# A macaron transformer block on Trainium2: the beginning of the first FFN in steps ordered by their inputs

## The chip, the core and the metric

The kernel runs on one core of a Trainium2 chip. The time is that of the device for one execution, in microseconds (us); lower is better. The trace is of one profiled execution and counts from the span's start. The engines are TensorE (PE; PEld is its weight load), VectorE (DVE), ScalarE (ACT), GpSimd (POOL) and SyncE (SP), which here issues transfers only.

## The reference

x is 1024 tokens by 256, in f32. Six blocks are added to it in turn: a ternary FFN (halved), attention with 16 heads, the same FFN again, a mixture of 16 experts (halved), a Mamba block, the experts again. Each block takes the layernorm of x. What matters here is the first FFN:

```
def absmean_quant(w):                       # of w1 (1024 x 256) and w2 (256 x 1024)
    scale = mean(abs(w))
    return sign(w) * (abs(w) >= 0.7 * scale)
n = (x - mean(x)) / sqrt(var(x) + 1e-5)     # per token
h = gelu(n @ w1_q.T + b1)
x = x + 0.5 * (h @ w2_q.T + b2)
```

## The kernel before

The function `steps` (L431) writes one list of named steps for the whole program. The program of each engine walks this list in order and, at each step that concerns it, waits for the semaphores that it needs, issues its instructions and signals. No planner moves anything: on each engine the order of the list is the order of the instructions, and an engine that waits holds back all that follows on it.

Tokens are handled in two chunks (ch 0 and 1) of 512, four tiles of 128 partitions each. Products take values split into two parts that TensorE can multiply fast: a high part (a rounding copy) and a low part (what is left).

The list begins as follows.
- `load`: SyncE issues the loads of w1, x's first half, the constants, w2, x's second half and two masks (L775 to L780); then, behind the second weight's quantisation, it clears the scatter buffer GX in device memory (L783).
- `abs 0`, for w1, runs over four engines. ScalarE writes the absolute values and their sum per partition (L1321; the absolute values themselves are not used). TensorE multiplies that sum by a matrix of ones, which spreads the total to all partitions (L919). VectorE then works four instructions: the threshold (L1528), its negative (L1530), the comparison `tm = w <= -threshold` over 2048 elements per partition (L1532), and the quantisation `(w >= threshold) - tm` into W1Q (L1534). GpSimd sets its constants at this step (L1943 to L1947).
- The layernorm of chunk 0, from `norm_steps(0, 0)`: `stat` twice (VectorE, mean and variance of two tiles each, L1558 and L1560), `rstd` (GpSimd adds epsilon and raises to the power -0.5, L1956 and L1960), `nrm` twice (VectorE, two tiles each, L1571), `tr` (TensorE, eight transposes, L511), `xn` twice (ScalarE copies the high part, L1328; VectorE subtracts it for the low part, L1578).
- `abs 1`: the same as `abs 0` for w2, into W2Q.
- `const`: VectorE casts three constants (L1537 to L1540); GpSimd halves the bias b2 (L1950), after its `rstd`.

Then the FFN: `xb` (GpSimd adds the halved bias to x, L1967, once the chunk is normalised), eight `up` steps per chunk (TensorE four matmuls by W1Q at L507, ScalarE gelu at L1338, VectorE splits the result at L1517 and L1519) and eight `down` steps (matmuls by W2Q at L507), with the layernorm of the next chunk in between. The projections' weights of the attention are loaded by SyncE behind `const` (L786) and split at L1341 (ScalarE) and L1596 (VectorE). The waits before TensorE's `up` are the low part of x and W1Q, and before its first `down` the split of h and W2Q.

Of the kernel before, what the change touches and what calls it, by code (L numbers as in the profile page):

```python
# [10 lines left out]
ALU = mybir.AluOpType  # L11
# [93 lines left out]
def norm_steps(s, ch):  # L105
    yield [("stat", s, ch, 0)]
    yield [("stat", s, ch, 1)]
    yield [("rstd", s, ch)]
    yield [("nrm", s, ch, 0)]
    yield [("nrm", s, ch, 1)]  # L110
    if (s, ch) == (5, 0):
        for k in range(2):
            yield [("tr1", s, ch, k), ("xn", s, ch, k)]
        return
    yield [("tr", s, ch)]
    yield [("xn", s, ch, 0)]
    yield [("xn", s, ch, 1)]


def ffn_steps(u):  # L120
    s = 2 * u
    if u:
        yield from norm_steps(s, 0)
    aside = iter([[("qld",)], [("wq",)], [("wo",)]]) if u == 0 else iter(())
    for ch in range(NCH):
        after = norm_steps(s, 1) if ch == 0 else norm_steps(s + 1, 0)
        yield [("xb", u, ch)]
        for f in range(8):
            yield [("up", u, ch, f)]
            yield next(after, [])  # L130
            if ch:
                yield next(aside, [])
            if f > 1:
                yield [("down", u, ch, f - 2)]
        yield [("down", u, ch, 6), ("down", u, ch, 7), ("xadd", u, ch)]
# [152 lines left out]
def moe_steps(u):  # L288
    s = 3 + 2 * u
    yield [("mld", u)]  # L290
    later = norm_steps(s, 1)
    yield [("route", u, 0)]
    for x in later:
        yield x
    yield [("top", u, 0)]
    yield [("route", u, 1), ("top", u, 1), ("rank", u), ("wsp", u)]
    yield [("sgu", u, 0, 0), ("pos", u), ("scat", u), ("wts", u)]
    yield [("sgu", u, 0, 1), ("smid", u, 0, 0), ("sgu", u, 1, 0), ("smid", u, 0, 1), ("sdn", u, 0, 0)]
    yield [("sgu", u, 1, 1), ("smid", u, 1, 0), ("sdn", u, 0, 1), ("smid", u, 1, 1), ("sdn", u, 1, 0), ("sdn", u, 1, 1)]
    yield [("sadd", u), ("fetch", u, 0), ("fetch", u, 1)]  # L300
    aside = iter([[x] for k in range(len(MW)) for x in (("mwl", k), ("mws", k))]) if u == 0 else iter(())
    n = len(PAIRS)
    for i in range(n + 3):
        if i < n:
            yield [("e1", u, i)]
            b = PAIRS[i][1]
            gi = (b - 1) // WB
            if (b % WB == 0 or b == NB) and gi + 2 < len(GROUPS):
                yield [("fetch", u, gi + 2)]
        if 0 <= i - 1 < n:  # L310
            yield [("e2", u, i - 1)]
        if 0 <= i - 2 < n:
            yield [("e3", u, i - 2)]
        if 0 <= i - 3 < n:
            yield [("e4", u, i - 3)]
            b = PAIRS[i - 3][1]
            if b % WB == 0 or b == NB:
                yield [("store", u, (b - 1) // WB)]
        yield next(aside, [])
    after = norm_steps(4, 0)  # L320
    for t in range(NT):
        yield [("comb", u, t)]
        if u == 0 and t >= TC:
            yield next(after)
    if u == 0:
        yield from after
        yield from norm_steps(4, 1)
# [96 lines left out]
def mamba_steps():  # L424
    yield [("An",)]
    yield from weave((chain(enter_steps(0), dt_alone()), 1), (chain(([] for _ in range(8)), enter_steps(1)), 1))
    yield from state_steps((dt_side(1), leave_side()))
    yield [("wld",), ("mol",)]


def steps():  # L431
    out = [("load",), ("abs", 0)]
    out += [x for seg in norm_steps(0, 0) for x in seg]
    out += [("abs", 1), ("const",)]
    for part in (ffn_steps(0), attention_steps(), [[("late",)]], ffn_steps(1), moe_steps(0), mamba_steps(), moe_steps(1)):
        for seg in part:
            out += seg
    return out + [("out",)]


def build(nc, d):
    plan = steps()

    args = {}
# [3 lines left out]
    def of(name, *more):  # L448

        return [k + (m,) for k in args[name] for m in more] if more else args[name]  # L450

    ctx = ExitStack()
    with ctx:
        def sb(name, shape, dt):
            return ctx.enter_context(nc.sbuf_tensor(name, shape, dt))

        def sig(name, keys, step=1):
            return Sig(ctx.enter_context(nc.semaphore(name)), keys, step)

        def own(name):  # L460
            return Own(ctx.enter_context(nc.semaphore(name)))

        pe, act, dve, pool, sp = nc.tensor, nc.scalar, nc.vector, nc.gpsimd, nc.sync
# [5 lines left out]
        W1Q = sb("W1Q", [P, 2, FF], R)  # L469
        W2Q = sb("W2Q", [P, 8, D], R)  # L470
# [6 lines left out]
        SM = sb("SM", [P, 320], F)  # L477
# [3 lines left out]
        FA = early.enter_context(nc.sbuf_tensor("FA", [P, NFA], F))  # L481
# [14 lines left out]
        def bank(i):  # L496
            return PS[:, i, :]
# [16 lines left out]
        d_own, a_own, p_own = own("s_dve_own"), own("s_act_own"), own("s_pool_own")  # L514
# [3 lines left out]
        pset = sig("s_pool_set", [("ones",), ("minus",), ("none",), ("mhalf",), ("zero",), ("b2h",)])  # L518
        gz = sig("s_gx_zero", [()], 16)
        asum = sig("s_abs", of("abs"))  # L520
        qsum = sig("s_abs_sum", of("abs"))
        wq = sig("s_wquant", of("abs"))
        con = sig("s_const", [()])
        var = sig("s_var", of("rstd"))
        rstd = sig("s_rstd", of("rstd"))
# [354 lines left out]
        def tensor_program():  # L880
# [30 lines left out]

            regs = {}
            for x, *a in plan:
                if x == "abs":
                    i, = a
                    if i == 0:
                        pe.wait_ge(*pset.at("ones"))
# [2 lines left out]
                elif x == "tr":  # L920
                    s, ch = a
                    if (s, ch) == (0, 0):
                        pe.wait_ge(*ldc.at())
                    if (s, ch) == (1, 1):
                        pr = claim_pair(x, s, ch)
                        out = [pr[:, 0, :], pr[:, 1, :]]
                    elif (s, ch) in ((4, 0), (4, 1), (3, 1), (5, 1)):
                        out = [bank(4 + 2 * (ch or s == 3)), bank(5 + 2 * (ch or s == 3))]
                    else:
                        out = [bank(6), bank(7)]  # L930
# [14 lines left out]
                elif x == "tr1":  # L945
                    s, ch, k = a
# [28 lines left out]
                elif x == "pj":  # L975
                    ch, w, u = a
# [9 lines left out]
                elif x == "vj":  # L986
# [3 lines left out]
                    for v in range(2):  # L990
                        i = 2 * n + v
# [9 lines left out]
                elif x in ("diag", "off"):  # L1001
                    ch, g, i, *h0 = a
                    bk = claim_pair(x, *a)
                    w = (ch * TC + i) * P
# [65 lines left out]
                elif x == "oproj":  # L1070
                    ch, i = a
# [6 lines left out]
                elif x == "route":  # L1078
                    u, ch = a
                    s = 3 + 2 * u  # L1080
# [18 lines left out]
                elif x == "sgu":  # L1099
# [13 lines left out]
                    w = WS[n]  # L1113
# [105 lines left out]
                elif x == "tru":  # L1219
                    ch, i = a  # L1220
# [47 lines left out]
                elif x == "mo":  # L1268
                    _, i = a
# [244 lines left out]
        def vector_program():  # L1514
# [4 lines left out]
                return dve.tensor_tensor(lo, src, hi.bitcast(F), ALU.subtract)  # L1519

            for x, *a in plan:
                if x == "abs":
                    i, = a
                    Q = (W1Q, W2Q)[i]
                    w, tm = FA[:, 4096 * i:4096 * i + 2048], FA[:, 4096 * i + 2048:4096 * i + 4096]
                    s = SM[:, i * 4:i * 4 + 4]
                    dve.wait_ge(*qsum.at(i))
# [2 lines left out]
                    dve.tensor_scalar(s[:, 2:3], s[:, 1:2], -1.0, None, ALU.mult).then_inc(*d_own.inc())  # L1530
                    dve.wait_ge(*d_own.at())
                    dve.tensor_scalar(tm, w, s[:, 2:3], None, ALU.is_le).then_inc(*d_own.inc())  # L1532
                    dve.wait_ge(*d_own.at())
                    dve.scalar_tensor_tensor(Q[:, :, :].rearrange("p a b -> p (a b)"), w, s[:, 1:2], tm, ALU.is_ge, ALU.subtract).then_inc(*wq.inc(i))  # L1534
                elif x == "const":
                    dve.wait_ge(*ldc.at())
                    dve.tensor_copy(HOT[:, :], cst("hot"))  # L1537
# [3 lines left out]
                elif x == "stat":  # L1541
                    s, ch, j = a
# [20 lines left out]
                elif x == "nrm":  # L1563
                    s, ch, j = a
# [8 lines left out]
                elif x == "xn":  # L1573
                    s, ch, k = a
# [22 lines left out]
                elif x == "rp1":  # L1597
                    ch, w, u = a
# [71 lines left out]
                elif x == "oproj":  # L1670
                    ch, i = a
# [116 lines left out]
                elif x == "e3":  # L1788
                    u, pi = a
                    w = (PAIRS[pi][1] - PAIRS[pi][0]) * P  # L1790
# [4 lines left out]
                elif x == "e4" and a[1] % 2 == 0:  # L1795
                    u, pi = a
                    o, w = (PAIRS[pi][0] % WB) * D, (PAIRS[pi][1] - PAIRS[pi][0]) * D
# [36 lines left out]
                elif x == "conv":  # L1834
                    ch, w = a
# [49 lines left out]
                elif x == "scan":  # L1885
                    ch, n, m = a
                    k = scd.no[ch, n, m] - 1
                    i = 16 * m + n
# [40 lines left out]
                elif x == "mox":  # L1929
                    _, i = a  # L1930
# [99 lines left out]

        sync_program()
        tensor_program()
        scalar_program()
        vector_program()
        gpsimd_program()

# [81 lines left out]
```

## Time and profile before

| | |
|---|---|
| median of 3 runs | 984.59 us (979.93 to 988.1) |
| the profiled execution | 983.99 us, its span 982.7 us |
| mean granted TensorE clock | 0.845 |
| TensorE busy (matmul) | 725.0 us, 74% of the span |
| VectorE busy | 600.3 us, 61% |
| ScalarE busy | 370.2 us, 38% |
| GpSimd busy | 313.8 us, 32% |
| transfers | 61.52 MB, mean 63 GB/s |

The busy shares are means over stages that have different limits: TensorE is busy 74% of the whole, but 9.56 of the first 30 us. The beginning has to be read from its own stretch of the timeline. In a row of the timeline the first number is the start, the second the time from the start of the first instruction to the end of the last of the xN merged ones; what stands in brackets is the idle time of that engine just before, and the instruction whose signal ended it. The granted clock is a share of TensorE's full 2.4 GHz.

### The profile page before, as it was taken

Reading aid. Unit: us, or ns where it says so; the run is one execution under the profiler, and the core shown is the slowest. Engines: PE = TensorE matmul, PEld = TensorE weight load, DVE = VectorE, ACT = ScalarE, POOL = GpSimd, SP = SyncE. Lnnn points to the kernel's source line nnn. Section 1 sums busy time; section 2 is a strip of 40 time slices with the busy share of each in tenths; the row PEclk is TensorE's granted clock in tenths of the full one; section 3 lists DMA queues with packets and bytes.
Section 4 is the critical chain, followed back from the end, with each engine's and each line's share of the span. In section 5 each row is a group of like instructions: output and inputs, shape, how many; then the busy total and the mean of one; then the engine's idle time right before and its main releaser. Section 6 shows DMA issues by size and latency. Waiting matters only on the chain. (4 is left out here: it accounts for less than half of the span.)

```text
span 982.7 us, 11038 instructions
## 1 busy us (share of the span) xinstructions
PE 725.0 (74%) x3706; PEld 497.1 (51%) x3706; DVE 600.3 (61%) x1012; ACT 370.2 (38%) x753; POOL 313.8 (32%) x370
## 2 busy tenths in 40 slices
PE   2974787788997796689329577699678898676970
PEld 1763544344432686578217344365345454565860
DVE  4974454665730585544357776698878998672323
ACT  3411044335663232033105645666443554121320
POOL 2142122201111210600330044468645677133005
PEclk9997677679986796989759879799989999767995
DMA  4858033020000601255310000000032000013434
GB/s 161 276 58 121 13 51 51 1 34 2 1 1 1 257 1 34 85 188 177 107 38 0 1 0 1 0 1 1 2 153 104 1 0 1 33 36 116 150 118 128
DMA packets 36104, 61.52 MB, mean 63 GB/s; under 512 B 7266, under 2 KB 27106, under 8 KB 34482
## 3 DMA queue, kind: packets, MB, share of 16 engines
q1 hardware_dynamic: 32978, 52.43, 18.9%
q0 software_dynamic: 3072, 8.39, 2.8%
q8 instruction: 31, 0.51, 0.2%
q14 instruction: 23, 0.19, 0.1%
HBM read 35.32 MB, written 17.43 MB: 54 GB/s over the span
## 5 line engine op out<-in xcount | busy, mean ns | idle before, releaser
L1267 PE MATMUL PS<-FB,C 128*128 128x512 f32 x256 | 136.2, 632 | 5.2 <-DVE FB L1915 4.9
L1362 ACT ACTIVATE FA<-PS 128x512 f32<-128x512 f32 (+3 forms) x192 | 80.3, 498 | 71.5 <-PE PS L1038 70.9
L2029 POOL TENSOR_TENSOR FB<-FB,RBF 128x512 f32<-128x512 f32 x51 | 65.9, 1291 | 86.1 <-DVE FB L1906 86.1
L511 PE MATMUL PS<-C,FB 128*128 128x128 f32 x250 | 44.8, 303 | 57.0 <-DVE FB L1571 38.3
L1992 POOL TENSOR_SCALAR_AFFINE_SELECT FA<-FA 128x128 f32<-128x128 f32 x128 | 36.3, 294 | 132.9 <-ACT FA L1362 130.9
L1639 DVE TENSOR_REDUCE FA<-PS 128x2 f32<-128x1024 f32 (+2 forms) x64 | 67.4, 1085 | 12.0 <-PE PS L1017 11.7
L2010 POOL DMA_INDIRECT FB<-GY,FB x32 | 30.6, 955 | 134.1 <-DMA GY<-FB 125.0
L1038 PE MATMUL PS<-RA 64*128 64x512 f32 (+3 forms) x192 | 64.5, 490 | 7.8 <-ACT FA L1362 6.2
L511 PEld LDWEIGHTS PS<-C,FB 128*128 128x128 f32 x250 | 35.4, 157 | 68.7 <-DVE FB L1571 39.5
L1161 PE MATMUL PS<-WE,FB 128*128 x248 | 61.3, 391 | 0.0
L1267 PEld LDWEIGHTS PS<-FB,C 128*128 128x128 f32 x256 | 47.3, 203 | 25.5 <-issue 13.0
L2020 POOL TENSOR_TENSOR FB<-WE,FB 128x512 f32<-128x512 f32 x32 | 43.4, 1355 | 47.8 <-ACT FB L1469 47.8
L1787 DVE TENSOR_TENSOR FB<-FB,PS 128x256 f32<-128x256 f32 (+1 forms) x32 | 13.2, 412 | 70.7 <-ACT FB L1400 70.5
L1038 PEld LDWEIGHTS PS<-RA 64*128 64x128 f32 x192 | 31.5, 224 | 45.9 <-ACT FA L1362 28.3
L507 PE MATMUL PS<-XN,RB 128*128 128x512 f32 x192 | 52.4, 435 | 1.9 <-DVE RB L1519 1.9
L1017 PE MATMUL PS<-RA 64*128 64x128 f32 (+3 forms) x288 | 48.6, 381 | 4.9 <-DVE FA L1639 2.7
L1328 ACT ACTIVATE XN<-PS 128x512 fp32r<-128x512 f32 x24 | 13.5, 593 | 97.9 <-PE PS L511 97.9
L1052 PE MATMUL PS<-FA 128*32 128x512 f32 (+3 forms) x384 | 48.2, 609 | 1.7 <-POOL FA L1992 1.7
L1161 PEld LDWEIGHTS PS<-WE,FB 128*128 128x128 f32 x248 | 46.4, 197 | 6.0 <-issue 0.6
L1256 PEld LDWEIGHTS PS<-RBF,WE 128*128 128x128 f32 x256 | 35.7, 205 | 24.9 <-issue 12.4
L507 PEld LDWEIGHTS PS<-XN,RB 128*128 128x128 f32 x192 | 40.3, 213 | 12.2 <-DVE RB L1519 2.8
L2001 POOL DMA_INDIRECT GX<-FB x32 | 31.7, 992 | 44.4 <-DVE FB L1732 35.2
(260 smaller groups left out, 1635.7 us busy)
## 6 DMA issues: line engine op xcount, KB each, us to landing
WE<-in_wr SPq DMA_DIRECT2D x8, 1536.0 KB, 11.4
FB<-GX SPq DMA_DIRECT2D x14, 512.0 KB, 4.7
GY<-FB SPq DMA_DIRECT2D x14, 512.0 KB, 3.2
RA<-RA SPq DMA_DIRECT2D x48, 128.0 KB, 4.8
GX<-FA SPq DMA_DIRECT2D x1, 3968.0 KB, 13.9
FA<-in_w SPq DMA_DIRECT2D x2, 1024.0 KB, 7.1
FA<-in_qkvo SPq DMA_DIRECT2D x1, 1536.0 KB, 18.8
FB<-in_we SPq DMA_DIRECT2D x4, 384.0 KB, 3.8
```

Of the source, the lines that this page charges most:

```text
L507: last = pe.matmul(out, a, b, start=start and i == 0, stop=stop and i == len(pairs) - 1, skip_group_check=skip)
L511: return pe.matmul(out, in_, ident, start=True, stop=True, is_transpose=True)
L1017: return pe.matmul(out, QT[r, 2 * g + hh // 2, ii * P:ii * P + P], KT[r, 2 * g + hh // 2, c0:c1], start=start, stop=stop, skip_group_check ...
L1038: pe.matmul(bk[:, c0:CH], KT[r, 2 * g + hh // 2, kt * P:kt * P + P], QT[r, 2 * g + hh // 2, c0:CH], start=True, stop=True).then_inc(*scs.i ...
L1052: t = pe.matmul(bank(7)[32 * hh:32 * hh + 32, c0:CH], V[:, kt, (4 * g + hh) * 32:(4 * g + hh) * 32 + 32], PT[(first_of + hh) % 12][:, c0:C ...
L1161: m = pe.matmul(bk[:, o:o + D], xt[:, o + k * P:o + k * P + P], WE[:, bass.ds(v + k * 256, 256)], start=k == 0, stop=k == 1)
L1267: pe.matmul(bank(m), ident, shc[k % 4], start=n == 0, stop=n == DN - 1).then_inc(*yad.inc(ch, n, m))
L1362: act.activation(PT[n % 12][:, c0:], bank(4 + ring_no[(x, *a)] % 3)[:, c0:], ACT.Exp, scale=0.25).then_inc(*exd.inc(*a))
L1639: r = dve.reduce_max(N3[c0 // CH][:, i, h:h + 2 * hpb].rearrange("p (h b) -> p b h", b=2), bk[:, :, 0:hpb * n].rearrange("p b (h n) -> p b ...
L1992: pool.affine_select(out=dd, in_=dd, compare_op=ALU.is_ge, fill=0.0, base=0, pattern=[[1, P]], channel_multiplier=-1).then_inc(*sel.inc(*a))
L2020: pool.tensor_tensor(sbb[k % 2], uu[ch][:, m, :], bs[(stb.no[ch, n] - 1) % 2], ALU.mult).then_inc(*bmd.inc(ch, n, m))
L2029: pool.tensor_tensor(shc[k % 4], sh[k % 5], Cs[(stc.no[ch, n] - 1) % 2], ALU.mult).then_inc(*cma.inc(ch, n, m))
```

## The change

The list begins in another order. The steps `abs 0` and `abs 1` keep ScalarE's part and GpSimd's constants alone. TensorE's product with the ones becomes the step `sum`; VectorE's threshold, its negative and the comparison become the step `cut`; the quantisation becomes the step `quant`. VectorE's order goes from (weight 1; statistics; normalisation; low part; weight 2; constants) to (statistics; cut 0; normalisation; quantisation 0; low part; cut 1; quantisation 1; constants). ScalarE takes w2's absolute values ahead of the two copies of x's high part. TensorE's and GpSimd's orders stay as they were, and so does SyncE's: what waited for the end of `abs` now waits for the end of `quant`.

```
 def steps():
-    out = [("load",), ("abs", 0)]
-    out += [x for seg in norm_steps(0, 0) for x in seg]
-    out += [("abs", 1), ("const",)]
+    stat0, stat1, rstd, nrm0, nrm1, tr, xn0, xn1 = (seg[0] for seg in norm_steps(0, 0))
+    out = [("load",), ("abs", 0), stat0, stat1, ("sum", 0), rstd, ("cut", 0), ("abs", 1), nrm0, nrm1, tr, ("quant", 0), xn0, xn1,
+           ("sum", 1), ("cut", 1), ("quant", 1), ("const",)]
...
-        qsum = sig("s_abs_sum", of("abs"))
-        wq = sig("s_wquant", of("abs"))
+        qsum = sig("s_abs_sum", of("sum"))
+        wq = sig("s_wquant", of("quant"))
...
             for x, *a in plan:          # TensorE
-                if x == "abs":
+                if x == "sum":
...
             for x, *a in plan:          # VectorE
-                if x == "abs":
+                if x == "cut":
...
                     dve.tensor_scalar(tm, w, s[:, 2:3], None, ALU.is_le).then_inc(*d_own.inc())
-                    dve.wait_ge(*d_own.at())
-                    dve.scalar_tensor_tensor(Q[:, :, :].rearrange("p a b -> p (a b)"), w, s[:, 1:2], tm, ALU.is_ge, ALU.subtract).then_inc(*wq.inc(i))
+                    cut_own = d_own.at()
+                elif x == "quant":
+                    i, = a
+                    Q = (W1Q, W2Q)[i]
+                    w, tm = FA[:, 4096 * i:4096 * i + 2048], FA[:, 4096 * i + 2048:4096 * i + 4096]
+                    dve.wait_ge(*cut_own)
+                    dve.scalar_tensor_tensor(Q[:, :, :].rearrange("p a b -> p (a b)"), w, SM[:, i * 4 + 1:i * 4 + 2], tm, ALU.is_ge, ALU.subtract).then_inc(*wq.inc(i))
```

## Rows read from the trace of the kernel before

**Rows 1.** One stretch: length, busy us of PE PEld DVE ACT POOL, clock, DMA share.
```profile
30.00:40.00 10.00, 9.18 (x58) 7.53 (x57) 9.54 (x19) 3.24 (x5) 4.27 (x3) 1.00 1.06 333
```


**Rows 2.** SyncE's timeline, its issues with us to landing, an idle stretch.
```profile
1.25 0.41 SPq L776 DMA_DIRECT2D X<-in_x  x1
2.17 0.70 SPq L778 DMA_DIRECT2D FA<-in_w  x1
...
X<-in_x SPq DMA_DIRECT2D x1, 512.0 KB, 6.3
...
FA<-in_w SPq DMA_DIRECT2D x1, 1024.0 KB, 9.4
...
13.60:26.70 13.10, 6.66 (x21) 5.38 (x22) 7.80 (x16) 5.42 (x7) 4.51 (x4) 1.00 0.00 0
```

**Rows 3.** Timeline of the first 28 us, all engines: start, duration, what.
```profile
5.55 1.91 ACT L1321 ACTIVATE FA<-FA 128x2048 f32<-128x2048 f32 x1 [3.48 <-DMA FA<-in_w]
...
8.29 0.16 DVE L1528 TENSOR_SCALAR SM<-PS 128x1 f32<-128x1 f32 x1 [8.29 <-PE PS L919]
...
12.27 0.42 DVE L1558 BATCH_NORM_STATS2 FA<-X 128x6 f32<-128x256 f32 x1
...
14.30 0.18 DVE L1560 BATCH_NORM_AGGREGATE FA<-FA 128x2 f32<-128x6 f32 x1
...
14.89 1.05 POOL L1960 TENSOR_TENSOR FA<-FA,SM 128x4 f32<-128x4 f32 x1
15.97 1.71 DVE L1571 TENSOR_SCALAR FA<-X,FA 128x256 f32<-128x256 f32 x4 [1.49 <-POOL FA L1960]
...
17.77 2.35 POOL L1967 TENSOR_TENSOR X<-X,SM 128x1024 f32<-128x1024 f32 x1 [0.87 <-DVE FA L1571]
18.96 1.09 ACT L1328 ACTIVATE XN<-PS 128x512 fp32r<-128x512 f32 x2 [11.40 <-PE PS L511]
19.59 1.29 DVE L1578 TENSOR_TENSOR XN<-PS,XN 128x512 fp32r<-128x512 f32 x2 [1.90 <-ACT XN L1328]
19.93 1.91 ACT L1321 ACTIVATE FA<-FA 128x2048 f32<-128x2048 f32 x1
...
22.43 4.88 PE L507 MATMUL PS<-XN,W1Q 128*128 128x512 f32 x12
22.61 0.16 DVE L1528 TENSOR_SCALAR SM<-PS 128x1 f32<-128x1 f32 x1 [1.73 <-PE PS L919]
...
22.99 1.29 DVE L1532 TENSOR_SCALAR FA<-FA,SM 128x2048 f32<-128x2048 f32 x1
24.31 2.35 DVE L1534 SCALAR_TENSOR_TENSOR W2Q<-FA,SM 128x2048 fp32r<-128x2048 f32 x1
...
27.07 0.42 DVE L1517 CAST RA<-FA 128x512 fp32r<-128x512 f32 x1
```

**Rows 4.** Timeline from 31 to 39 us, VectorE and GpSimd.
```profile
31.76 0.69 DVE L1519 TENSOR_TENSOR RA<-FA,RA 128x512 fp32r<-128x512 f32 x1
31.89 1.46 POOL L1960 TENSOR_TENSOR FA<-FA,SM 128x4 f32<-128x4 f32 x1
32.37 0.42 DVE L1517 CAST RA<-FA 128x512 fp32r<-128x512 f32 x1
...
35.95 2.50 POOL L1967 TENSOR_TENSOR X<-X,SM 128x1024 f32<-128x1024 f32 x1 [2.60 <-DVE FA L1571]
...
36.23 2.76 DVE L1519 TENSOR_TENSOR RA<-FA,RA 128x512 fp32r<-128x512 f32 x1
```

**Rows 5.** SyncE's load of the projections, its landing, and ScalarE taking it up.
```profile
27.19 7.48 SPq L786 DMA_DIRECT2D FA<-in_qkvo  x1
...
FA<-in_qkvo SPq DMA_DIRECT2D x1, 1536.0 KB, 18.8
...
46.00 2.76 ACT L1341 ACTIVATE RA<-FA 128x3072 fp32r<-128x3072 f32 x1
```

**Rows 6.** Busy us from 100 to 225 us, columns as in rows 1.
```profile
100.00:225.00 125.00, 101.09 (x570) 58.26 (x568) 70.00 (x93) 43.47 (x99) 23.78 (x70) 0.72 0.19 28
```

More of the change, by code:

```diff
@@ L1521, in vector_program @@
             for x, *a in plan:
-                if x == "abs":
+                if x == "cut":
                     i, = a
-                    Q = (W1Q, W2Q)[i]
                     w, tm = FA[:, 4096 * i:4096 * i + 2048], FA[:, 4096 * i + 2048:4096 * i + 4096]
```

## The prediction

> **What bounds the kernel now.** I began with the busy time of each engine in stretches, to see whether a shift in the beginning can reach the end. From 30 to 40 us VectorE is busy 9.54 of 10 us [rows 1]; it takes each gelu result apart for TensorE, so whatever time it reaches that work earlier, the stage can take. Then the timeline of the first 28 us, read for the idle time in front of VectorE's instructions [rows 3]. VectorE does nothing before 8.29 (it waits for the sum of the first weight), then 1.49 for GpSimd's power, 1.90 for ScalarE's copy of the transposed x, 1.73 for the sum of the second weight. Between these waits it works without a break, and at 27.07 it reaches the first split of the FFN, from which on it has a backlog: the 12 matmuls of the first three "up" steps ended at 22.43 + 4.88 = 27.31. So the beginning is VectorE's own work plus four waits, and the question is how many of them are filled.
>
> The loads, from the issues and landings [rows 2]: x's first half is there at 1.25 + 6.3 = 7.55, W2 at 2.17 + 9.4 = 11.57, and from 13.60 to 26.70 the transfer engines are idle, so everything loaded is in by 13.60.
>
> **The change, part by part.** No arithmetic is added or removed; all durations stay, and I lay them out again in the new order [rows 3].
>
> *Statistics first.* They start when x has landed, 7.55, plus the 0.05 that ScalarE also took after its landing: 7.60. They took 12.27 to 14.48, so 2.21: until 9.81. The first weight's sum is awaited at 8.29 and is hidden under them.
>
> *Cut 0* (threshold, its negative, comparison). From the threshold's first instruction to the comparison 22.99 - 22.61 = 0.38, the comparison 1.29: 10.20 to 11.49. GpSimd's power meanwhile would start 14.89 - 14.48 = 0.41 after the statistics: 10.22, beside the comparison. This meeting is not in the old trace. Nearest are a power that met a two-input VectorE subtraction: that one ended at 31.76 + 0.69 = 32.45, and the power took 1.46 instead of 1.05, until 33.35, so 0.90 behind it [rows 4]. A GpSimd operation is thus held until VectorE's large one is over. Applied: 11.49 + 0.90 = 12.39, normalisation at 12.42. Free of it, the normalisation starts at 11.49, right behind the comparison. I take 12.42, because the comparison is due 0.02 ahead; both ends stay.
>
> A rule speaks for the same delay even where the power is first. The row shows a cast of 0.42 at 32.37 that ran in full while that power was in progress [rows 4]. The Trainium skill, page "SBUF — State Buffer", section "Who interferes with whom", says that issue order decides, and that the one that starts first keeps the port pair shared by VectorE and GpSimd for its whole instruction. By that, a power that is first would push the comparison to 11.27, and the gain below would be about 4.0; by the row, a power that is first delays nothing, and it would be 5.1. The sum does not need this, since it takes the other order.
>
> *Normalisation* 1.71: 12.42 to 14.13. GpSimd's halved bias still runs beside it, as before. *Transposes and copies to the high part*: the first copy began 18.96 - 15.97 = 2.99 after the normalisation's start, both are over 4.08 after it: 15.41 to 16.50. ScalarE now has the second weight's absolute values ahead of these copies: from 11.57 for 1.91 and a short read of the accumulator, until about 13.7. It stands in order there, with 1.7 of room; were W2 to land later than 13.3, the copies would be late by as much.
>
> *Quantisation 0* fills the wait for the copies: 14.13 + 2.35 = 16.48. GpSimd's addition of the bias to x starts 0.09 after the normalisation, 14.22, and both read two operands from SBUF. Again the old order has no such meeting. Nearest: such an addition at 35.95 for 2.50, during which a VectorE subtraction begun at 36.23 took 2.76 instead of 0.69 [rows 4]; whoever is second waits. VectorE is first by 0.09 here, so the addition waits until 16.48 and lasts to about 18.85. If the addition gets in first, quantisation 0 is pushed to 16.57, by 2.4: the other end.
>
> *Subtractions for the low part* 1.29: 16.48 to 17.77. They read one operand from PSUM, and before they ran beside the same addition at full speed (19.59, with the addition on from 17.77 to 20.12). *Sum 1* on TensorE comes after the transposes, by 17.1, and has waited for nothing; VectorE does not notice it.
>
> *Cut 1*: its comparison would start at 17.77 + 0.38 = 18.15, but it reads and writes SBUF while the addition still runs until 18.85: it starts there (0.7 lost; nothing if the two don't collide). From comparison to the end of quantisation 1 it was 24.31 + 2.35 - 22.99 = 3.67, to 22.52, and the casts of the constants put the first split 0.41 behind: 22.93. Before 27.07: **4.1 us earlier**. Without any collision the same steps give 21.31 (5.8), with the addition ahead of quantisation 0 they give 24.68 (2.4).
>
> *TensorE's first matmuls* no longer wait for sum 1: they start at 17.8 and, at the old 4.88, are through by 22.7, before VectorE's first split: covered, though by 0.2 only for all twelve; the first split needs just the first four of them, so it is this that has room. If quantisation 1 came much earlier, these matmuls would be late next. *SyncE's queue* is moved too: clearing the scatter buffer, the projections' load, the rope's load and the pads behind them wait for quantisation 1 and the constants, and so go 4.1 earlier with them. The projections' load was issued at 27.19 and landed 18.8 later, at 45.99; ScalarE takes it up at 46.00 [rows 5]. It depends on the same instruction as the rest, so it moves along. No other transfer is in the way, the loads being in by 13.60.
>
> Everything behind 27.07 depends on these two heads, so I forecast the whole program 4.1 us shorter: 983.99 - 4.1 = **979.9 us**. The profiled execution is 0.6 below the median of the three runs, 984.59, which spread from 979.93 to 988.1. A measurement of this kernel tells about 1% (9.8 us) from no change, so this is inside it.
>
> **Rivals.**
> (a) *The addition takes the pair first* and quantisation 0 waits: gain 2.4, 981.6. For it: 0.09 us is little, and the held subtraction shows what it costs [rows 4]. Against: VectorE goes from the normalisation to the quantisation in order, GpSimd first needs the signal.
> (b) *The gain is swallowed on the way*: 984.0. It would need a transfer that doesn't move with quantisation 1. The projections' load is taken up on its landing [rows 5]; if its landing hung on something else, ScalarE and then VectorE would wait the 4.1 out there. Against: the queue issues it only behind quantisation 1.
> (c) *Slower*: TensorE's clock. From 100 to 225 us the granted clock is 0.72 and TensorE busy 101.09 of 125 us [rows 6]: a mean between the two levels (1.2 and 2.4 GHz, which are 0.5 and 1.0), so it swings. A shift of 4 us changes how the gaps fall. If the mean there goes to 0.66, these matmuls take 101.09 x (0.72/0.66 - 1) = 9.2 longer: 989.1. It makes the kernel slower than 984.59 once the clock there is below 0.688. For it: three runs of one program differ by 8.2 us. Against: behind 27.07 every gap stays as long as it was, since all move together.
> (d) *The same clock the other way*: 0.76 gives 101.09 x (1 - 0.72/0.76) = 5.3 off: 974.6.
> That the edit does not do what it says I rule out: the order of each engine's program comes straight from the list of steps.
>
> **How the numbers follow.** Forecast (gains from 5.8, without collisions, to 4.1) 0.57; (a) 0.13; (b) 0.08; (c) 0.10; (d) 0.12. Range 974 to 987: down to (d), and up past (a) and (b) by the 3.5 that the highest run of before stands over its median; most of (c) and part of (d) stay outside, under 0.2 together. Faster by over 1% means under 974.7: half of (d), and as much again from the forecast where a run falls 4.7 low, as the lowest run of before did: 0.13. Slower by over 1% means over 994.4, a clock of 0.63 by (c): 0.04. The rest, 0.83.
>
> **What would show it.** In the changed profile: statistics at 7.6; the power 1.0 or over 2 us long; the normalisation at 11.5 or 12.4; quantisation 0 of 2.35 (else (a)) with the addition behind it lasting over 4; cut 1's comparison of 1.29 or up to 2; the first up matmul near 17.8; the first split near 22.9; the projections' load taken up near 41.9. If the split is early and the end is not, compare the granted clock from 96 to 221 us with 0.72. A second weight landing after 13.3, or a normalisation later than 12.6, would make my sum wrong.

## The result and the profile after

The changed kernel takes 981.49 us (median of 20 runs, 974.7 to 983.56) against 985.68 us (20 runs, 979.93 to 988.46): 4.19 us less. The ratio is 0.9954, with a 95% interval from 0.9935 to 0.9973, which is a gain of 2.7 to 6.4 us. The forecast was 979.9 from a profiled execution of 983.99, 4.1 less. The gain is clear of noise and under 1%. The profiled execution took 981.75, 2.24 less than that of before: part of its gain was lost late, as told below.

The beginning of the changed kernel, from its timeline (start, duration, engine, line, what; idle time before it and its releaser in brackets). It answers to [rows 3]:

```profile
7.56 0.43 DVE L1562 BATCH_NORM_STATS2 FA<-X 128x6 f32<-128x256 f32 x1 [7.56 <-DMA X<-in_x]
...
9.60 0.18 DVE L1564 BATCH_NORM_AGGREGATE FA<-FA 128x2 f32<-128x6 f32 x1
...
10.05 1.29 DVE L1531 TENSOR_SCALAR FA<-FA,SM 128x2048 f32<-128x2048 f32 x1
10.19 2.06 POOL L1964 TENSOR_TENSOR FA<-FA,SM 128x4 f32<-128x4 f32 x1
11.57 1.91 ACT L1321 ACTIVATE FA<-FA 128x2048 f32<-128x2048 f32 x1 [3.94 <-DMA FA<-in_w]
12.28 1.71 DVE L1575 TENSOR_SCALAR FA<-X,FA 128x256 f32<-128x256 f32 x4 [0.95 <-POOL FA L1964]
...
13.91 2.34 DVE L1538 SCALAR_TENSOR_TENSOR W1Q<-FA,SM 128x2048 fp32r<-128x2048 f32 x1
14.07 4.39 POOL L1971 TENSOR_TENSOR X<-X,SM 128x1024 f32<-128x1024 f32 x1 [0.87 <-DVE FA L1575]
...
15.26 1.09 ACT L1328 ACTIVATE XN<-PS 128x512 fp32r<-128x512 f32 x2 [1.68 <-PE PS L511]
16.18 1.28 DVE L1582 TENSOR_TENSOR XN<-PS,XN 128x512 fp32r<-128x512 f32 x2
...
17.51 5.11 PE L507 MATMUL PS<-XN,W1Q 128*128 128x512 f32 x12 [1.85 <-DVE XN L1582]
...
17.74 1.81 DVE L1531 TENSOR_SCALAR FA<-FA,SM 128x2048 f32<-128x2048 f32 x1
19.59 2.35 DVE L1538 SCALAR_TENSOR_TENSOR W2Q<-FA,SM 128x2048 fp32r<-128x2048 f32 x1
...
22.35 0.42 DVE L1517 CAST RA<-FA 128x512 fp32r<-128x512 f32 x1
...
41.30 2.77 ACT L1341 ACTIVATE RA<-FA 128x3072 fp32r<-128x3072 f32 x1
```

Read VectorE's brackets first. The old waits of 1.90 and 1.73 us are gone, and the first one ends at 7.56 instead of 8.29. Of the 1.49 for GpSimd's power, ahead of the normalisation, 0.95 is left. The two other lines to see are GpSimd's: its power lasts 2.06 (1.05 before) with VectorE's comparison beside it, and its addition 4.39 (2.35 before) with quantisation 0 beside it. The second comparison takes 1.81 instead of 1.29. The first split, at 27.07 before, stands at 22.35: **4.72 earlier**. The projections' load, taken up at 46.00 before [rows 5], is taken up at 41.30, 4.70 earlier.

### The profile page after: what moved, and what is told of

The parts are those of the page before. It is cut to its first block and busy times, and to the rows that moved or that the text cites. A ratio compares the mean times of both kernels' runs of the same rounds, so it can differ in the third digit from the quotient of the medians.

```text
span 980.5 us, 11038 instructions
## 1 busy us (share of the span) xinstructions
PE 726.6 (74%) x3706; PEld 498.8 (51%) x3706; DVE 600.8 (61%) x1012; ACT 370.5 (38%) x753; POOL 317.3 (32%) x370
```

## The experiments

For each run, four landmarks show where its time was won or lost: VectorE's first split, the last addition of the first FFN to x (the DVE line that adds the `down` product), GpSimd's layernorm operation at the start of the second expert block (855.77 before), and the span. All are starts from the timelines in us; behind each stands the difference from the profile of before. Each row is one execution. Where the statistics come first they start when x has landed, between 7.39 and 7.71, and the split varies with that.

| kernel | first split | end of first FFN | second expert block | span |
|---|---|---|---|---|
| before | 27.07 | 66.47 | 855.77 | 982.7 |
| changed | 22.35 (-4.72) | 61.75 (-4.72) | 852.64 (-3.13) | 980.5 |
| again | 22.45 (-4.62) | 61.86 (-4.61) | 852.05 (-3.72) | 978.5 |
| after_timed | 22.27 (-4.80) | 63.19 (-3.28) | 853.76 (-2.01) | 981.1 |
| p_stat | 24.74 (-2.33) | 65.70 (-0.77) | 856.60 (+0.83) | 984.2 |
| p_abs1 | 25.24 (-1.83) | 64.62 (-1.85) | 856.10 (+0.33) | 983.5 |
| p_quant | 24.67 (-2.40) | 65.58 (-0.89) | 856.50 (+0.73) | 983.8 |
| no_bias | 21.79 (-5.28) | 61.22 (-5.25) | 852.64 (-3.13) | 980.0 |
| bias_first | 24.42 (-2.65) | 65.42 (-1.05) | 856.16 (+0.39) | 983.6 |
| pow_ahead | 21.78 (-5.29) | 61.17 (-5.30) | 852.22 (-3.55) | 979.7 |
| bias_split | 22.31 (-4.76) | 63.25 (-3.22) | 852.39 (-3.38) | 979.0 |
| p_stat_fill | 24.62 (-2.45) | 64.00 (-2.47) | 855.70 (-0.07) | 983.2 |
| fill_all | 22.10 (-4.97) | 63.01 (-3.46) | 853.36 (-2.41) | 979.3 |

**The theory**: the gain is the sum of VectorE's filled waits, less what the two meetings with GpSimd cost, and everything behind the first split moves with it. **The rivals**: the gain needs the whole order and no part brings any; the meetings cost nothing or something else stretches VectorE; a clock or a transfer takes the gain back further on.

**One part at a time.** The old order with one move each, written in the list of steps:

```
p_stat:  load, abs 0, stat0, stat1, sum 0, rstd, cut 0, quant 0, nrm, tr, xn, abs 1, sum 1, cut 1, quant 1
p_abs1:  load, abs 0, sum 0, cut 0, quant 0, stat0, stat1, rstd, abs 1, nrm, tr, xn, sum 1, cut 1, quant 1
p_quant: load, abs 0, sum 0, cut 0, stat0, stat1, rstd, nrm, tr, quant 0, xn, abs 1, sum 1, cut 1, quant 1
```

> The old order with the statistics of x alone moved to the front. Theory of filled waits: VectorE starts at 7.56, comparison and quantisation 0 lie over GpSimd's power (itself stretched to about 2 by the comparison), normalisation at 13.75 instead of 15.97, the rest as before: first split at 24.85 (before 27.07), 25.7 if the power is also held through the quantisation. Rival, that only the total order brings the gain: split not below 26.3, which is the 0.7 of the earlier start.

> The old order with ScalarE's absolute values of the second weight alone moved ahead of the copies of x's high part. Theory of filled waits: the 1.73 that VectorE waited for the second sum go, nothing else changes, first split at 25.3, first up matmul near 20.9 instead of 22.43. Rival: ScalarE, in order, starts the copies late and the wait moves there: first copy later than 18.96, split not below 26.5.

> The old order with quantisation 0 alone moved behind the normalisation. Theory of filled waits: the wait of 1.90 for the copies is filled, statistics at 9.97, normalisation at 13.7, GpSimd's addition held by the quantisation (over 4 us long) but over before the second comparison: split at 24.8. Rival, that the addition takes the port pair first: quantisation 0 takes over 4 us and the split is at 26 or later.

Measured: splits at 24.74, 25.24 and 24.67, each within 0.13 of the theory's number. In p_stat and p_abs1 the timeline of VectorE shows the wait that each took away and the ones that it left:

```profile
13.77 1.59 DVE L1575 TENSOR_SCALAR FA<-X,FA 128x256 f32<-128x256 f32 x4
...
17.26 1.29 DVE L1582 TENSOR_TENSOR XN<-PS,XN 128x512 fp32r<-128x512 f32 x2 [1.90 <-ACT XN L1328]
...
20.28 0.16 DVE L1527 TENSOR_SCALAR SM<-PS 128x1 f32<-128x1 f32 x1 [1.73 <-PE PS L919]
```

```profile
15.97 1.71 DVE L1575 TENSOR_SCALAR FA<-X,FA 128x256 f32<-128x256 f32 x4 [1.49 <-POOL FA L1964]
...
19.59 1.29 DVE L1582 TENSOR_TENSOR XN<-PS,XN 128x512 fp32r<-128x512 f32 x2 [1.90 <-ACT XN L1328]
...
20.79 0.15 DVE L1527 TENSOR_SCALAR SM<-PS 128x1 f32<-128x1 f32 x1
```

p_stat (first fence) has no wait ahead of the normalisation and keeps the 1.90 and the 1.73; p_abs1 (second) keeps the 1.49 and the 1.90 and has none for the second sum. No part needs the others. They don't add up, though: 2.33 + 1.83 + 2.40 = 6.56, the whole order 4.72. In p_stat quantisation 0 still covers the power, and in p_quant the comparison does not meet it; all together, 0.95 of the power lies open again, and the second comparison comes so early that it runs into the addition, for 0.52. Besides, p_quant shortens the wait for the second sum by 0.27 (to 1.46), which the gain of p_abs1 already holds.

**The meetings with GpSimd.** Three edits of the changed kernel, one each:

```
 # no_bias (GpSimd, step xb)
+    if u == ch == 0:
+        pool.memset(SM[:, 310:311], 0.0).then_inc(*xbd.inc(u, ch))
+        continue
 # bias_first (VectorE, step quant)
     dve.wait_ge(*cut_own)
+    if i == 0:
+        dve.wait_ge(*xbd.at(0, 0))
 # pow_ahead (VectorE, step cut)
+    if i == 0:
+        dve.wait_ge(p_own.sem, 1)
     dve.wait_ge(*qsum.at(i))
```

> The changed kernel without GpSimd's addition of the halved bias to the first chunk of x (a small memset gives the signal instead; chunk 0 thus lacks b2 once). If the 0.52 by which the second comparison is longer (1.81 for 1.29) is GpSimd holding the port pair: the comparison takes 1.29 and the first split is at 21.83. If it is something else (TensorE or ScalarE beside it): 1.81 and 22.35 again.

> The changed kernel with quantisation 0 waiting until the addition of the bias is over: the rival in which the addition takes the pair first, made to happen. By the rows: addition 14.07 to 16.42 (2.35), quantisation 0 16.45 to 18.8, second comparison unhindered at 1.29, split at 24.5, which is 2.15 later than 22.35 and still 2.6 before the old 27.07. If the later steps had room to hide it: split below 23.5.

> The changed kernel with cut 0 waiting for GpSimd's first small operation, so that the power starts some 0.3 ahead of the comparison instead of 0.14 behind it. By the old trace's cast that ran inside a power: the power takes 1.05 to 1.15, the comparison 1.29 from 10.5 to 11.8, normalisation at 11.85, split at 21.9. By the rule that the first one keeps the pair for its whole instruction: the comparison ends at 12.5 (over 2 us long by the record), normalisation 12.55, split 22.6.

no_bias leaves out the addition of b2 to the first chunk: the second comparison takes 1.29 again, and the split comes at 21.79 (expected 21.83). The 0.52 is GpSimd's addition. bias_first: quantisation 0 waits 2.54 for the addition, and the split is at 24.42 (expected 24.5). This wait is one for a semaphore, so the run gives the price of rival (a), about 2.1, and not proof that an addition that is first holds a quantisation. It does show that the addition, with no quantisation beside it, takes its 2.35 again. Rival (a) did not happen, since VectorE was 0.16 ahead. pow_ahead fits its first expectation on VectorE (split at 21.78, expected 21.9) and neither one on GpSimd, as the timeline around its power shows:

```profile
10.02 1.66 POOL L1966 TENSOR_TENSOR FA<-FA,SM 128x4 f32<-128x4 f32 x1
...
10.35 1.29 DVE L1533 TENSOR_SCALAR FA<-FA,SM 128x2048 f32<-128x2048 f32 x1
...
11.71 1.71 DVE L1577 TENSOR_SCALAR FA<-X,FA 128x256 f32<-128x256 f32 x4
```

The power is 0.33 ahead and does not hold the comparison, which takes its 1.29. Yet the power, due to end at 11.07, ends at 11.68, 0.04 behind the comparison's end at 11.64. GpSimd's operation is held at its end as well. fill_all, below, has the same edit and shows it again: its power, 0.34 ahead, takes 1.66, and its comparison 1.29. The normalisation starts at 11.71, right after the comparison, so that the power's delay costs nothing here, and the split comes at 21.78, 0.57 earlier than in the changed kernel; 0.17 of that is x's landing, after which the statistics began at 7.39 here.

**Shorter holds.** All additions of a bias to a chunk as four operations of 256 columns:

```
-    pool.tensor_tensor(xa, xa, b2h.unsqueeze(1).broadcast_to([P, TC, D]), ALU.add).then_inc(*xbd.inc(u, ch))
+    for i in range(TC):
+        t = pool.tensor_tensor(xa[:, i, :], xa[:, i, :], b2h, ALU.add)
+    t.then_inc(*xbd.inc(u, ch))
...                                         # the same for the attention's bias
```

> The changed kernel with GpSimd's additions of a bias to a chunk of x (two in each FFN, two in the attention) each as four operations of 256 columns instead of one of 1024. If a VectorE subtraction is held until GpSimd's running instruction ends and no longer: the subtractions of 2.76 at 31.53, 54.44 and 339.98 shrink to 0.7 to 1.4, 1.4 to 2 us each, 4 to 6 us in all, of which the FFN passes on at least half: 976 to 979 us against 981.5. If GpSimd, being ready again at once, gets the pair back ahead of VectorE: 2.76 as before and 981.5.

Measured: 981.57 us (10 runs), ratio to before 0.9965 (0.9946 to 0.9985): nothing beyond the changed kernel, and not the 4 to 6 us that were expected. The holds did shrink, as VectorE's timeline shows for the first one, and the gain was covered:

```profile
31.48 1.10 DVE L1519 TENSOR_TENSOR RA<-FA,RA 128x512 fp32r<-128x512 f32 x1
34.47 0.43 DVE L1517 CAST RA<-FA 128x512 fp32r<-128x512 f32 x1 [1.89 <-ACT FA L1338]
```

The subtraction held for 2.76 before [rows 4] takes 1.10, but the cast behind it waits 1.89 for ScalarE's gelu and starts where it did in the changed kernel, 4.75 ahead of its old 39.22. The hold lay under a wait. It is the same at the two other places: 1.10 and 1.11 instead of 2.76, and then waits of 3.43 and 1.83 for the gelu.

**Does the gain reach the end?** In the changed kernel's own profile it does to 846 us (4.4 of 4.7 left), then two losses: a small load for the second expert block lands 3.0 after its issue, not 1.8, and the first eight expert matmuls take 3.63 instead of 2.65. The same program was profiled again, and once more in the last group:

> The changed kernel, profiled a second time. If the 1.25 us lost at the second router's weights and the 1.0 us lost at its first expert matmuls are chance of one execution: first split again at 22.35 (within 0.1), statistics of the second expert block's router near 851.4 instead of 852.64, and these two losses gone or of another size. If they belong to the changed order: the same two losses at the same places, span again 980.5.

> The changed kernel once more, timed beside the version with filled gaps: 981.5, within 1.5; split at 22.4.

In `again` both losses are gone (1.5 and 2.63), but it lost 1.3 us between 115 and 135 us and 0.3 more between 323 and 495; its span is 978.5. In `after_timed` (median 981.75 of 7 runs, ratio 0.9945, 0.9923 to 0.9966) 1.5 us are lost already between the split and the end of the FFN. So these losses belong to the execution and not to the order.

The place of that 1.5 is the same in p_stat, p_quant, bias_first, bias_split and after_timed. There TensorE waits about 3 us for a split of h, which stands on VectorE behind the split of the projections' weights (3.33), and then goes on. Busy time in stretches of the changed kernel, then of after_timed (same program; columns as in [rows 1], the third number from the end is the granted clock):

```profile
46.30:49.30 3.00, 0.06 (x1) 0.06 (x1) 2.97 (x4) 0.42 (x1) 2.92 (x2) 1.00 0.70 75
49.30:52.30 3.00, 3.00 (x11) 2.76 (x12) 2.96 (x5) 0.00 (x0) 2.86 (x3) 0.50 0.72 70
52.30:57.30 5.00, 4.24 (x29) 3.55 (x28) 4.83 (x7) 1.29 (x3) 2.50 (x1) 0.96 0.66 66
```

```profile
46.20:49.20 3.00, 0.04 (x1) 0.04 (x1) 2.97 (x4) 0.62 (x1) 2.92 (x2) 1.00 0.71 76
49.20:50.90 1.70, 1.70 (x11) 1.55 (x12) 1.67 (x4) 0.00 (x0) 1.64 (x3) 0.90 0.74 67
50.90:57.20 6.30, 5.16 (x21) 3.98 (x20) 6.13 (x7) 0.69 (x1) 3.72 (x2) 0.50 0.67 68
```

Both fall to half the clock (1.2 GHz) after this gap. In the first the fall comes with the work and is over after some 3 us, in which VectorE is busy 2.96 of 3.00 and loses nothing. In the second the work begins at the full clock, the fall comes over a microsecond later, and more than 6 us run at half. VectorE is busy there too; it pays behind them, at a cast that needs a gelu of these matmuls. That cast in the changed kernel, then in after_timed, from VectorE's timelines:

```profile
57.42 0.43 DVE L1517 CAST RA<-FA 128x512 fp32r<-128x512 f32 x1 [0.22 <-ACT FA L1338]
```

```profile
58.85 0.43 DVE L1517 CAST RA<-FA 128x512 fp32r<-128x512 f32 x1 [1.75 <-ACT FA L1338]
```

The other profiles divide the same way. In the five that lost 1.5 to 1.6 here, eight matmuls of 256 columns some 5 us behind the gap take 2.06, and the cast waits 1.72 or more. In the six without a fill that lost nothing (before, changed, again, p_abs1, no_bias, pow_ahead) they take 1.19 to 1.20, and the cast waits 0.21 to 0.23. As a test, the gap of p_stat, where 1.5 had gone too, was filled:

```
 elif x == "down":                          # TensorE
...
+    if (u, ch, f) == (0, 1, 2):
+        for _ in range(9):
+            pe.matmul(bank(7), W1Q[:, 0, 0:P], xn(0, 1)[0], start=True, stop=True)
     pe.wait_ge(*hsp.at(u, ch, f))
```

> The old order with the statistics first (split at 24.74 there, 2.3 ahead of before, of which 1.5 were lost between 50 and 95 us), and nine matmuls into an unused PSUM bank in TensorE's gap of 3.2 us behind 48.4, so that the gap is filled. If the loss comes from TensorE's clock falling after that gap: granted clock 1.00 from 51.7 to 61.7, the matmuls of 256 columns at 1.2 per eight and not 2.06, and the layernorm at 95.25 (before) at -2.3, not -0.9. If the loss belongs to the order (GpSimd, transfers): -0.9 as in the run without them.

TensorE's timelines from the gap on, p_stat first, then p_stat_fill:

```profile
51.63 1.23 PE L507 MATMUL PS<-W2Q,RA 128*128 128x256 f32 x8 [3.24 <-DVE RA L1519]
...
57.27 2.06 PE L507 MATMUL PS<-W2Q,RA 128*128 128x256 f32 x8
```

```profile
48.10 2.20 PE L969 MATMUL PS<-XN,W1Q 128*128 128x512 f32 x9
51.49 1.21 PE L507 MATMUL PS<-W2Q,RA 128*128 128x256 f32 x8 [1.20 <-DVE RA L1522]
...
56.78 1.19 PE L507 MATMUL PS<-W2Q,RA 128*128 128x256 f32 x8
```

With the gap filled, the clock stays at 1.00, the eight matmuls take 1.19 instead of 2.06, and the FFN ends 2.47 ahead of before instead of 0.77. So the loss at this place is the clock's. That the fill is what kept the clock up is not shown by this one execution: six profiles without a fill lost nothing either, and fill_all, with the same fill, lost 1.5. Nor does the gain last: the layernorm at 326.44 (before) is 1.50 ahead, of 2.83 at 95.25, and the span is 983.2 against 984.2.

**All of it.** pow_ahead, that fill, and 24 matmuls in each expert block's wait for its first tokens:

> The changed kernel with the power ahead of the comparison (split at 21.8) and with matmuls into an unused PSUM bank in three gaps of TensorE: nine ahead of the second projections' gap in the FFN, 24 in each wait of about 9 us for the first scattered tokens of an expert block. If the clock that falls in these gaps is what the first matmuls behind them pay: the first eight expert matmuls take 1.9 to 2.0 instead of 2.6 to 3.7 and the eight transposes ahead of them 1.2 instead of 1.97, 1.5 to 2.5 per expert block: 977 to 979 us against 981.5, and a spread of runs no larger than before. If the gaps are covered or the fill delays the work: 981 or more.

Measured: 980.02 us (7 runs, 976.99 to 983.82), ratio 0.9939 (0.9917 to 0.996). Beside after_timed on the same chip, 981.75, the intervals overlap, so it is not shown to be faster than the changed kernel. The expectation on the expert blocks missed, as TensorE's timeline of the first one shows:

```profile
408.55 5.74 PE L1136 MATMUL PS<-XN,RB 128*128 128x512 f32 x24
417.86 1.97 PE L511 MATMUL PS<-C,FB 128*128 128x128 f32 x8 [3.57 <-DMA FB<-GX]
419.74 3.69 PE L1167 MATMUL PS<-WE,FB 128*128 x8
```

The fill was too short: it ended 3.57 before the tokens landed, and the transposes and first expert matmuls took their old 1.97 and 3.69. In the FFN the fall came too, but later, behind the shorter gaps that follow: its end is 3.46 ahead of before, of 4.97 at the split. The split itself came at 22.10 and not at 21.8, since x landed at 7.71 here.

## Why the prediction was right, and where it was not

- *Statistics first*: forecast at 7.60, measured 7.56. *Cut 0*: the comparison was forecast from 10.20, measured 10.05, as VectorE's small instructions followed at once.
- *The power held by the comparison*: forecast until 12.39, measured until 12.25; the normalisation at 12.42, measured 12.28. This was the row of the meeting with a subtraction, and its 0.90 behind the end of VectorE's operation is there again: 11.34 + 0.91.
- *Quantisation 0 in the wait for the copies, ahead of the addition*: forecast 2.35, measured 2.34; the low part forecast at 16.48, measured 16.18. Beyond the 0.14 of the normalisation, this is VectorE's starts: without a wait ahead of it, an instruction begins 0.07 to 0.08 before the recorded end of the one ahead (13.91, with the normalisation recorded until 13.99).
- *Cut 1 held by the addition*: this is the single term that was mis-sized most. Forecast was a loss of 0.7 and a comparison over at 20.14; it lost 0.52 and was over at 19.55. The comparison was due 0.41 earlier than forecast (17.74 for 18.15) and the addition ended 0.39 earlier (18.46 for 18.85), so these two cancel. The rest is that the comparison was over 1.09 behind the addition's recorded end, and not its full 1.29.
- *First split*: forecast 22.93, measured 22.35, so 4.72 gained and not 4.14; the 0.58 is the 0.41 and the 0.18 above, less 0.01. *Projections' load taken up*: forecast 41.9, measured 41.30. *First up matmul*: 17.8, measured 17.51, and covered as said.
- *Everything behind moves along*: right for the order and wrong as it was argued. The case against rival (c) said that behind 27.07 every gap stays as long as it was. The gap looked at does (3.25 before, 3.24 in the changed kernel), but what TensorE pays behind a gap depends on when its clock falls, and two profiled executions of one program differ in that by 1.4 us (61.75 and 63.19 at the end of the first FFN). So the clock of rival (c) does move the time, at 1 to 1.5 us and not 9.2, and with the execution and not with the order. At the place named for it the changed kernel's profile is as before: from 96 to 221 us its granted clock is 0.72 [rows 6]. `again` is not: from 115.3 to 140.3 its clock is 0.70 and the changed kernel's 0.82, and its 1.3 us are lost right there; p_stat_fill loses as much at the same work. The other losses that were traced lie at 50 to 60 us, at the first expert matmuls and at a small load. Each comes to 1 to 1.6 us, and over many runs the medians keep 4.19 of the 4.72. That the missing 0.5 is this clock was not shown; it is less than the interval can tell.
- *The number*: that 4.1 was forecast and 4.19 measured is partly luck. The split gained 0.58 more than forecast, and the way behind it, which the forecast let through whole, took 0.5 back.
- *Rival (a)* did not happen; forced by a semaphore, it cost 2.07 (24.42 for 22.35). *Rival (b)* did not happen either: the load was taken up on time. *Rival (d)* was not seen.

On the rule weighed there: the Trainium skill, "SBUF — State Buffer", section "Who interferes with whom", says that whichever starts first holds the shared pair for its whole instruction and the other one fully waits. It holds here to within 0.2 us where VectorE is first (the power behind the comparison, the addition behind quantisation 0) and where the addition is first (the second comparison, and the subtraction in [rows 4]). For the power ahead of a comparison it does not: the comparison ran its 1.29 inside the power, and it was the power that ended 0.6 late. In p_stat, too, quantisation 0 started at 11.50 inside a power that ran until 12.38, and took its 2.35.

## What to carry to other kernels

Where one engine has a few instructions and waits on three others in turn, lay its instructions out by when their inputs are there, and price each new neighbour: the moves were worth 6.56 us one by one and 4.72 together. A meeting that the old trace doesn't have was priced to within 0.2 us by the same kind of meeting elsewhere in it. A gain of a few us at the front comes out of the medians of many runs; a single profile can show half of it.

## What the runs showed of the hardware

- GpSimd's power that starts ahead of VectorE's comparison (by 0.33 us) doesn't hold it (1.29 us), but is itself held to that comparison's end (1.66 us instead of 1.05); two executions show it.
- GpSimd's addition of 128x1024 (2.35 us) that starts ahead of a VectorE subtraction or comparison holds it: 2.76 us instead of 0.69, and 1.81 instead of 1.29.
- The instant at which TensorE's granted clock falls behind a gap is not tied to the program: after a gap of 3 us it came with the work in one execution and over 1 us later in another, and the stretch at half clock was some 3 us in one and over 6 in the other.
- A load of 16 KB landed after 1.5 to 1.8 us or after 3.0 to 3.7 us, in different executions; what decides it stays open.
